# Attention messages as per-head products, and sort masks and local indices read from PSUM

## The chip, the cores and the metric

The kernel runs on one core of a Trainium2 chip. The metric is the device time of one execution in microseconds (us), the median of several runs. PE is the matrix engine, DVE the vector engine, ACT the scalar engine, POOL the GpSimd engine, SP the engine that issues most plain DMAs.

## What is computed

The reference chains four graph layers over 3125 nodes of 256 features and 50,000 edges. Only the first one, a graph attention with four heads, and the sorting of edges that goes with it, is touched here.

```python
h = (x @ W).reshape(n, NHEAD, OUT_FEATS)          # 4 heads of 64 features
e = h_l[row] + h_r[col]
e = jnp.where(e > 0, e, ALPHA * e)
m = jax.ops.segment_max(e, row, num_segments=n)
ex = jnp.exp(e - m[row])
denom = jax.ops.segment_sum(ex, row, num_segments=n)
att = ex / (denom[row] + 1e-16)
msg = att[:, :, None] * h[col]                    # each head's 64 features times one number per edge
out = jax.ops.segment_sum(msg, row, num_segments=n)
```

The three later layers sum messages over the other end of the edges, `dst`, and one of them also needs the weighted degree of each node.

## The kernel before

Nodes lie in 25 tiles (`T`) of 125 (`P`); edges are sorted by the tile of their node into 220 units (`UNITS`) of two groups (`G`) of 128 edges. Each phase is a software pipeline over units: the helper `turns` calls a `step(v, r, on)` for every engine, written out in full for the first units (80 in the maxima, 128 in the attention) and as a hardware loop for the rest. Every engine runs its own stream in the written order, and semaphores tie the streams together. Three parts matter.

**The maxima (`maxima`, about 380 to 1040 us).** For each unit POOL gathers rows of `rows_h` by an indirect DMA (line 655, two per unit), SP writes them out to `spill`, ACT adds scores to a one-hot matrix, PE transposes, and DVE takes maxima (line 1158) and folds them into `MX` (line 1165). Beside the first 80 units, DVE does a piece of the counting sort of the edges by `dst` per unit: `sort_beside(v)`. `mask_tiles` writes, for each of the 25 tiles, which of the 400 edges of a partition (`EC`) belong to it; `scan` turns a mask into running counts; `place` adds the tile's base and multiplies by the mask; `gather_ranks` adds the 25 results up (line 934); `find_places` and `pass_thresholds` follow.

**The attention (`attention`, about 1049 to 1640 us).** ACT reloads a unit from `spill` by DMA. DVE adds the finished sums of an older unit (`accumulate`, line 1095), makes one-hot matrices (line 1083), computes the scores in three small operations (lines 1223, 1228, 1242, 1248), and in `weigh(g)` (line 1233) multiplies the gathered features of a group, 256 numbers per edge, with the four attention numbers of that edge. PE needs DVE's scores and messages and ACT's exponentials to make the sums, and DVE needs PE's sums two steps on. `degrees` (lines 1186 to 1193) builds, beside the first 120 units or so, one-hot matrices for 20 chunks of 20 columns of edges, from which PE counts the degrees.

**The scatter (`scatter_records`, line 634).** While the attention runs, POOL writes the edges' records into `by_dst` with 400 indirect DMAs, of which each sends 125 records to the places that the sort found. When all have landed, SP reads the headers back (`DH<-by_dst`), and only then can DVE write the index list `DIDX` (line 1288) with which POOL gathers for the next phase. Before that line stands, in DVE's stream, the end of the attention: `add_attention` and the projection `l1a` (lines 1013 and 1285). So the next phase starts when both the scatter's list and the attention's rows are there.

Of the kernel before, what the change touches and what calls it, by code (L numbers as in the profile page):

```python
# [20 lines left out]
ALU = mybir.AluOpType  # L21
# [104 lines left out]
def build(nc, x, src, dst, edge_attr_3, edge_attr_64, edge_weight, L0_gnn_W, L0_gnn_a_l, L0_gnn_a_r,  # L126
# [15 lines left out]
    with ExitStack() as ctx:  # L142
# [713 lines left out]
        def _(dve):  # L856
# [257 lines left out]
            def sort_beside(v):  # L1114

                if v == 0:
                    find_tiles("dst")
                elif v in (1, 2):
                    mask_tiles(halves[v - 1])
                elif 3 <= v < 3 + T:  # L1120
                    ins = scan(v - 3)
                    if v == 2 + T:
                        link(ins)
                        count_tiles()
                elif v == 36:
                    find_bases(1)
                elif 37 <= v < 37 + T:
                    ins = place(v - 37)
                    if v == 36 + T:
                        link(ins)  # L1130
                elif v in (62, 63):
                    link(gather_ranks(halves[v - 62], (rank, adjust)[v - 62]))
                elif v == 64:
                    find_places("dst")
                elif v == 65:
                    link(dve.memset(tile_f[:, :], 0.0))
                elif 66 <= v < 74:
                    pass_thresholds(1 + (v - 66) * 3, 4 + (v - 66) * 3)
                elif v == 74:
                    link(dve.tensor_copy(DTILE[:, :], tile_f[:, :]))  # L1140
                elif v == 75:
                    link(split(link, head[:, :, 2], [weight_parts[:, k, :] for k in range(3)], at_row))

            link(dve.memset(MX[:, :], -BIG))

            def maxima(v, r, on):
# [5 lines left out]
                if isinstance(v, int) and v < MHEAD:  # L1152
                    sort_beside(v)
# [27 lines left out]
            def degrees(c, second):  # L1181

                o, cols = c % 2, slice(c * CJ, (c + 1) * CJ)
                if not second:
                    wait_past(dve, deg_taken, c - 1)
                    dve.tensor_tensor(deg_own[:, o, :, :], IOTA[0:P, 0:P].unsqueeze(1).broadcast_to([P, CJ, P]),
                                      head[:, cols, 0].unsqueeze(2).broadcast_to([P, CJ, P]), ALU.is_equal)
# [8 lines left out]
            def close_degrees():  # L1196
# [9 lines left out]
                dve.sem_inc(deg_final, 1)  # L1206

            def attention(v, r, on):
# [21 lines left out]
                def weigh(g):  # L1230

                    k = r % RING
                    return dve.tensor_tensor(
                        msg[:, k, g, 0:D].rearrange("p (h f) -> p h f", h=HEADS),
                        gat[:, k, g, 0:D].rearrange("p (h f) -> p h f", h=HEADS),
                        msg[:, k, g, D:AW].unsqueeze(2).broadcast_to([128, HEADS, HD]), ALU.mult)
# [541 lines left out]
```

## Time and profile before

| what | value |
|---|---|
| time before, median of 3 runs (lowest to highest) | 6081.26 us (6068.0 to 6082.4) |
| the profiled execution's own time | 6075.32 us |
| its span in the profile | 6073.5 us |
| DVE busy over the span | 4167.2 us (69%) |
| POOL busy over the span | 3714.4 us (61%) |
| PE busy over the span | 4177.0 us (69%) |

No engine is busy all the time, since phases with different limits follow each other. The page of the profile gives sums over the whole execution; what sets the time of a phase is read from the rows in order of time. A row of a timeline gives start and duration in us, the engine, the line, what is written and read, and in brackets how long the engine sat idle before and on what. Two operations of one engine can overlap in these rows, because the tail of one runs while the next has started: how much room an operation takes in its engine's stream is the distance from its start to the next start.

### The profile page before, as it was taken

What the parts mean: (1) busy time and instruction counts of PE and PEld (TensorE: products, weight loads), DVE (VectorE), ACT (ScalarE), POOL (GpSimd) and SP (SyncE); (2) the same over time, 40 slices, a digit from 0 to 9 for tenths busy, and PEclk for the clock granted to TensorE, in tenths of its full rate; (3) what the DMA queues carried; (4) which work ended last, traced back from release to release, by engine and by line L of the source; (5) the groups of instructions that cost most, each with busy time, mean ns of one, the idle gap of its engine ahead of it and who ended that gap; (6) DMA issues with size and microseconds to landing.
All of it is one profiled execution on the core that took longest, in us unless ns stands there. A gap on an engine that the chain in (4) does not pass through costs nothing.

```text
span 6073.5 us, 105272 instructions
## 1 busy us (share of the span) xinstructions
PE 4177.0 (69%) x20572; PEld 2899.7 (48%) x20573; DVE 4167.2 (69%) x13820; ACT 2165.8 (36%) x6376; POOL 3714.4 (61%) x3670
## 2 busy tenths in 40 slices
PE   4765675678646666767377776777767777777774
PEld 3225564555435544444254444555545555555553
DVE  8998776987745555333566556777767777777766
ACT  1037896333322222000011111455524555245552
POOL 3766675887847773777357770577705776067750
PEclk6775565877778786666599998999989999899997
DMA  6125677556576664333345551466615667066660
GB/s 200 18 71 170 185 213 158 133 135 150 132 107 183 184 183 97 105 105 105 49 107 131 131 122 25 124 181 181 172 31 152 182 181 162 25 175 180 181 141 21
DMA packets 630843, 802.98 MB, mean 132 GB/s; under 512 B 314149, under 2 KB 469144, under 8 KB 630709
## 3 DMA queue, kind: packets, MB, share of 16 engines
q0 software_dynamic: 172672, 419.96, 28.6%
q1 hardware_dynamic: 393244, 294.45, 17.0%
q10 hardware_dynamic: 64792, 87.10, 5.2%
q8 instruction: 45, 0.74, 0.1%
q14 instruction: 90, 0.73, 0.0%
HBM read 638.15 MB, written 160.78 MB: 132 GB/s over the span
## 4 chain that ended last, share of the span: by engine, by line
DVE 26%; POOL 25%; issue 22%; DMA 12%; PE 6%; DVEq 6%; ACT 3%; SPq 0%; ACTq 0%; POOLq 0%
POOL gat L655 16%; POOL by_dst L634 8%; DMA gat<-rows,DIDX 7%; DVE msg L1472 5%; DVE small L1464 5%; DVEq L352 3%; PE ps L1547 2%; ACT small L847 2%; PE ps L1601 2%; DVE wide L1158 2%; DVE KEEP L1068 1%; DMA gat<-rows_h,SIDX 1%; DMA spill<-gat 1%; DVE KEEP L1066 1%; DVE KEEP L1065 1%
## 5 line engine op out<-in xcount | busy, mean ns | idle before, releaser
L655 POOL DMA_INDIRECT gat<-rows,DIDX x2640 | 2510.7, 951 | 1672.4 <-issue 716.2
L1095 DVE TENSOR_TENSOR ACC<-ps,ACC 125x256 f32 (+2 forms) x1540 | 635.2, 412 | 833.0 <-PE ps L1601 552.9
L1601 PE MATMUL ps<-msg,ohw 128*125 128x258 f32 (+1 forms) x3520 | 1013.0, 413 | 12.3 <-ACT ohw L837 10.8
L1601 PE MATMUL ps<-gat,oh 128*125 128x256 f32 x1760 | 712.9, 548 | 430.2 <-DMA gat<-rows,DIDX 245.5
L1601 PEld LDWEIGHTS ps<-gat,oh 128*125 128x125 f32 x1760 | 421.6, 264 | 641.0 <-issue 328.3
L1601 PEld LDWEIGHTS ps<-msg,ohw 128*125 128x125 f32 x3520 | 642.6, 203 | 96.5 <-ACT ohw L837 14.8
L1735 PE MATMUL ps<-BT,DH 125*128 x1320 | 368.2, 279 | 445.5 <-DVE msg L1472 305.2
L774 ACT ACTIVATE msg<-oh,gat 128x125 f32<-128x125 f32 x1760 | 522.5, 385 | 304.8 <-DMA gat<-rows_h,SIDX 206.9
L634 POOL DMA_INDIRECT by_dst<-BT x400 | 541.4, 1353 | 145.9 <-issue 120.4
L655 POOL DMA_INDIRECT gat<-rows_h,SIDX x440 | 448.6, 1020 | 226.9 <-issue 114.7
L1620 PE MATMUL ps<-IDENT,msg 128*125 128x128 f32 x1760 | 416.7, 412 | 238.5 <-DVE MX L1165 153.1
L837 ACT ACTIVATE ohw<-DH,small 128x125 f32<-128x125 bf16 x1320 | 454.5, 392 | 340.8 <-DVE small L1459 340.8
L843 ACT ACTIVATE msg<-msg 128x512 f32<-128x512 f32 x660 | 415.7, 630 | 431.8 <-DVE msg L1472 431.8
L1620 PEld LDWEIGHTS ps<-IDENT,msg 128*125 128x125 f32 x1760 | 360.9, 304 | 294.4 <-ACT msg L774 149.5
L1464 DVE BATCH_NORM_STATS2 small<-msg 128x6 f32<-128x256 f32 x1320 | 494.0, 416 | 2.1 <-ACT msg L843 2.1
L1472 DVE TENSOR_TENSOR msg<-ps,gat 128x512 f32<-128x512 f32 x660 | 445.3, 675 | 45.2 <-DMA gat<-rows,DIDX 42.2
L1735 PEld LDWEIGHTS ps<-BT,DH 125*128 125x128 bf16 x1320 | 129.5, 98 | 718.0 <-issue 709.5
L1083 DVE TENSOR_SCALAR oh<-IOTA,DH 128x125 f32<-128x125 f32 x1320 | 379.3, 345 | 0.3 <-issue 0.3
L1736 PE MATMUL ps<-BT,DH 125*128 x1320 | 366.8, 278 | 0.0
L1738 PE MATMUL ps<-SH,DH 96*128 96x256 bf16 x1320 | 364.4, 276 | 0.0
L1737 PE MATMUL ps<-KEEP,DH 125*128 x1320 | 362.5, 275 | 0.0
L1601 PE MATMUL ps<-msg,oh 128*125 128x256 f32 x880 | 254.7, 414 | 147.8 <-DVE msg L1368 80.7
(272 smaller groups left out, 6902.5 us busy)
## 6 DMA issues: line engine op xcount, KB each, us to landing
DH<-turned_of SPq DMA_DIRECT2D x660, 192.0 KB, 2.7
spill<-gat SPq DMA_DIRECT2D x220, 260.0 KB, 2.9
gat<-spill ACTq DMA_DIRECT2D x220, 260.0 KB
gat<-rows,DIDX POOLq DMA_INDIRECT x2640
turned_of<-msg SPq DMA_DIRECT2D x220, 192.0 KB, 2.5
by_dst<-msg SPq DMA_DIRECT2D x20, 792.0 KB, 17.4
ohT<-by_dst SPq DMA_DIRECT2D x220, 64.0 KB
BT<-in_edge_attr SPq DMA_DIRECT2D x50, 250.0 KB
```

Source lines behind the costliest of these rows:

```text
L634: pool.indirect_dma_start(by_dst, bass.IndirectOffsetOnAxis(ap=place_of["dst"][:, k:k + 1], axis=0), record[:, r, j, :], None).then_inc(sc ...
L655: pool.indirect_dma_start(gat[:, r, g, 0:width], None, table, bass.IndirectOffsetOnAxis(ap=index[:, v * G + g:v * G + g + 1], axis=0)).the ...
L774: ins = act.activation(cand[:, r % 2, h, g, :], oh[:, r, g, 0:P], ACT.Identity, bias=gat[:, r, g, D + h:D + h + 1])
L837: ins = act.activation(ohw[:, o % 2, g, :], tring[:, k, g * 128:g * 128 + P], ACT.Copy, scale=small[:, 8 + o * 2 + g:9 + o * 2 + g])
L843: act.activation(msg[:, o, :, 0:D], msg[:, o, :, 0:D], ACT.Relu).then_inc(msg_relu, 1)
L1083: ins = dve.tensor_scalar(dest[:, r, g, 0:P], (IOTAB if dest is ohb else IOTA)[:, 0:P], head_[:, bass.ds(col, 1)], None if scale is None e ...
L1095: dve.tensor_tensor(A[:, bass.ds(t * aw, width)], psum[6 + r % 2][0:P, 0:width], A[:, bass.ds(t * aw, width)], ALU.add).then_inc(acc_done, 1)
L1464: ins = dve.bn_stats(small[:, 16 + g * 6:22 + g * 6], msg[:, o, g, 0:D])
L1472: dve.tensor_tensor(msg[:, o, :, 0:D], psum[2 + o % 2][:, :].rearrange("p (g f) -> p g f", g=G), gat[:, o, :, 0:D], ALU.add).then_inc(msgs, 1)
L1601: ins = pe.matmul(psum[6 + r % 2][0:P, 0:width], lhs(g), rhs(g), start=(g == 0), stop=(g == G - 1))
L1620: ins = pe.transpose(psum[2 + 2 * (r % 2) + h // 2][0:P, (h % 2) * 256 + g * 128:(h % 2) * 256 + g * 128 + 128], cand[:, r % 2, h, g, :], ...
L1735: pe.matmul(place, own_T, BTB[0:P, bass.ds(t * 2 * D, D)], start=True, stop=False)
```

## The change

The messages of `weigh(g)` are written as four operations per group, one per head of 64 features, each with its attention number as an operand per partition. In the sort, the 25 masks are no longer built at once in SBUF: each is made in PSUM one unit before it is used, once for its scan and once more for its `place`, and the sum over the 25 results comes in five pieces of five tiles. The local indices that `degrees` compares against are copied once to PSUM and read there.

```diff
-                elif v in (1, 2):
-                    mask_tiles(halves[v - 1])
-                elif 3 <= v < 3 + T:
-                    ins = scan(v - 3)
...
+            def mask_in_psum(t):
+                return ca.mark(dve.tensor_scalar(psum[6 + t % 2][0:P, 0:EC], bucket, IOTA[0:P, t:t + 1], None, ALU.is_equal))
...
+                if 2 <= v < 2 + T:
+                    t = v - 2
+                    ca.await_(masked)
+                    ins = dve.tensor_tensor_scan(half_of(t)[1], ones_row, psum[6 + t % 2][0:P, 0:EC], 0.0,
+                                                 ALU.mult, ALU.add)
...
-                elif 37 <= v < 37 + T:
-                    ins = place(v - 37)
...
+                if 38 <= v < 38 + T:
+                    t = v - 38
+                    ca.await_(masked)
+                    prefix = half_of(t)[1]
+                    ins = dve.scalar_tensor_tensor(prefix, prefix, base[:, t:t + 1], psum[6 + t % 2][0:P, 0:EC],
+                                                   ALU.add, ALU.mult)
...
-                elif v in (62, 63):
-                    link(gather_ranks(halves[v - 62], (rank, adjust)[v - 62]))
-                elif v == 64:
+                if 1 <= v < 1 + T:
+                    return mask_in_psum(v - 1)
+                if 37 <= v < 37 + T:
+                    return mask_in_psum(v - 37)
+                if 64 <= v < 69:
+                    i = v - 64
+                    prefix = KEEP[:, i * 5 * EC:(i + 1) * 5 * EC] if i < 3 else ACC[:, (i - 3) * 5 * EC:(i - 2) * 5 * EC]
+                    link(dve.tensor_reduce(adjust if i else rank, prefix.rearrange("p (t j) -> p j t", j=EC), AX_X, ALU.add))
+                    if 0 < i < 4:
+                        link(dve.tensor_tensor(rank, rank, adjust, ALU.add))
+                elif v == 69:
                     find_places("dst")
...
                     dve.tensor_tensor(deg_own[:, o, :, :], IOTA[0:P, 0:P].unsqueeze(1).broadcast_to([P, CJ, P]),
-                                      head[:, cols, 0].unsqueeze(2).broadcast_to([P, CJ, P]), ALU.is_equal)
+                                      psum[4][0:P, cols].unsqueeze(2).broadcast_to([P, CJ, P]), ALU.is_equal)
...
+            link(dve.tensor_copy(psum[4][0:P, 0:EC], head[:, :, 0]))
...
                     k = r % RING
-                    return dve.tensor_tensor(
-                        msg[:, k, g, 0:D].rearrange("p (h f) -> p h f", h=HEADS),
-                        gat[:, k, g, 0:D].rearrange("p (h f) -> p h f", h=HEADS),
-                        msg[:, k, g, D:AW].unsqueeze(2).broadcast_to([128, HEADS, HD]), ALU.mult)
+                    for h in range(HEADS):
+                        ins = dve.tensor_scalar(msg[:, k, g, h * HD:(h + 1) * HD], gat[:, k, g, h * HD:(h + 1) * HD],
+                                                msg[:, k, g, D + h:D + h + 1], None, ALU.mult)
+                    return ins
```

The steps after `find_places` (thresholds, copy of the table) move five units on, and the split of the weights moves from unit 75 to unit 63.

In DVE's stream at the start of the maxima, this is what stood there before: one-hot matrices (line 1149), the two builds of all masks (line 900), the first scan (line 910), then a maximum.

```order
L1149 TENSOR_SCALAR oh<-IOTA,SH 128x125 x2
L900 TENSOR_TENSOR DH<-IOTA,Y 125x6000
L1149 TENSOR_SCALAR oh<-IOTA,SH 128x125 x2
L900 TENSOR_TENSOR ACC<-IOTA,Y 125x4000
L1149 TENSOR_SCALAR oh<-IOTA,SH 128x125 x2
L910 SCALAR_TENSOR_TENSOR KEEP<-Y,DH 125x400
L1158 TENSOR_REDUCE wide<-ps 125x2 x2
```

And at the same place of the changed kernel, where line 1166 makes the one-hot matrices, line 1115 a mask and line 1124 the scan:

```order
L1166 TENSOR_SCALAR oh<-IOTA,SH 128x125 x2
L1115 TENSOR_SCALAR ps<-Y,IOTA 125x400
L1166 TENSOR_SCALAR oh<-IOTA,SH 128x125 x2
L1124 SCALAR_TENSOR_TENSOR KEEP<-Y,ps 125x400
L1115 TENSOR_SCALAR ps<-Y,IOTA 125x400
L1166 TENSOR_SCALAR oh<-IOTA,SH 128x125 x2
L1124 SCALAR_TENSOR_TENSOR KEEP<-Y,ps 125x400
L1115 TENSOR_SCALAR ps<-Y,IOTA 125x400
L1176 TENSOR_REDUCE wide<-ps 125x2 x2
```

The two large builds are gone; every unit with a scan now has one operation on 400 columns more, and the units with a `place` likewise.

In DVE's stream in a unit of the attention, from the first small operation to the next unit's `accumulate`, before:

```order
L1223 TENSOR_TENSOR small<-ps,gat 128x8
L1083 TENSOR_SCALAR oh<-IOTAB,SH 128x125 x2
L1228 SCALAR_TENSOR_TENSOR small<-small 128x8
L1233 TENSOR_TENSOR msg<-gat,msg 128x256
L1242 TENSOR_TENSOR small<-small,ps 128x8
L1233 TENSOR_TENSOR msg<-gat,msg 128x256
L1248 TENSOR_SCALAR small<-small 128x8
L352 TENSOR_LOAD STILE
L1095 ISA
L1095 TENSOR_TENSOR ACC<-ps,ACC 125x260
```

And now, with the messages at line 1254:

```order
L1243 TENSOR_TENSOR small<-ps,gat 128x8
L1083 TENSOR_SCALAR oh<-IOTAB,SH 128x125 x2
L1248 SCALAR_TENSOR_TENSOR small<-small 128x8
L1254 TENSOR_SCALAR msg<-gat,msg 128x64 x4
L1262 TENSOR_TENSOR small<-small,ps 128x8
L1254 TENSOR_SCALAR msg<-gat,msg 128x64 x4
L1268 TENSOR_SCALAR small<-small 128x8
L352 TENSOR_LOAD STILE
L1095 ISA
L1095 TENSOR_TENSOR ACC<-ps,ACC 125x260
```

Nothing changes its place; two operations of 256 columns have become eight of 64.

## Rows read from the trace of the kernel before

**Rows 1.** Chain that ended last, in order of time: start, us, what.
```profile
1717.24 35.07 DMA DH<-by_dst
```

**Rows 2.** Timeline of DVE, the list of the next phase.
```profile
1752.33 0.56 DVE L1288 CAST DIDX<-DH 128x440 int32<-128x440 f32 x1 [39.24 <-DMA DH<-by_dst]
```

**Rows 3.** Line 634: duration ns min/median/max, first and last start us.
```profile
L634 POOL DMA_INDIRECT by_dst<-BT x400: 1182/1189/3815, 1038.4 to 1710.6; - x134
```

**Rows 4.** Costliest groups: count | busy us, mean ns of one | idle before.
```profile
L634 POOL DMA_INDIRECT by_dst<-BT x400 | 541.4, 1353 | 145.9 <-issue 120.4
```

**Rows 5.** Timeline of all engines around one chunk of degrees.
```profile
1100.36 2.75 DVE L1186 TENSOR_TENSOR KEEP<-IOTA,BT 125x2500 bf16<-125x2500 f32 x1
1100.42 3.75 POOL L634 DMA_INDIRECT by_dst<-BT  x1 [0.30 <-issue]
```

**Rows 6.** Busy us and instructions in two stretches: PE, PEld, DVE, ACT, POOL, clock, DMA.
```profile
1049.00:1415.00 366.00, 267.03 (x1940) 194.72 (x1941) 325.16 (x1254) 116.28 (x388) 302.92 (x208) 0.76 0.57 136
1415.00:1640.00 225.00, 184.01 (x1092) 125.39 (x1090) 163.16 (x824) 82.25 (x274) 177.49 (x145) 0.81 0.64 153
```

**Rows 7.** Line 1248, once per unit, in the first stretch of the attention.
```profile
L1248 DVE TENSOR_SCALAR small<-small x129: 156/164/381, 1049.3 to 1414.5; 128x8 f32<-128x8 f32 x129
```

**Rows 8.** Line 1248 in the second stretch.
```profile
L1248 DVE TENSOR_SCALAR small<-small x91: 155/164/376, 1417.3 to 1635.6; 128x8 f32<-128x8 f32 x91
```

**Rows 9.** Timeline of DVE, one unit of the attention.
```profile
1458.72 0.43 DVE L1095 TENSOR_TENSOR ACC<-ps,ACC 125x260 f32 x1 [0.22 <-PE ps L1601]
...
1459.14 0.67 DVE L1083 TENSOR_SCALAR oh<-IOTAB,SH 128x125 bf16<-128x125 bf16 x2
...
1459.54 0.42 DVE L1233 TENSOR_TENSOR msg<-gat,msg 128x256 f32<-128x256 f32 x1
1459.87 0.15 DVE L1242 TENSOR_TENSOR small<-small,ps 128x8 f32<-128x8 f32 x1
...
1460.28 0.16 DVE L1248 TENSOR_SCALAR small<-small 128x8 f32<-128x8 f32 x1
1460.61 0.43 DVE L1095 TENSOR_TENSOR ACC<-ps,ACC 125x260 f32 x1 [0.17 <-PE ps L1601]
```

**Rows 10.** Timeline of DVE in another unit, with line 1083 stretched.
```profile
1440.65 0.81 DVE L1083 TENSOR_SCALAR oh<-IOTAB,SH 128x125 bf16<-128x125 bf16 x2
...
1441.06 0.43 DVE L1233 TENSOR_TENSOR msg<-gat,msg 128x256 f32<-128x256 f32 x1
1441.51 0.16 DVE L1242 TENSOR_TENSOR small<-small,ps 128x8 f32<-128x8 f32 x1
```

**Rows 11.** Groups by line and shape: busy us, mean ns of one.
```profile
L1233 DVE TENSOR_TENSOR msg<-gat,msg 128x256 f32<-128x256 f32 x440 | 181.9, 417 | 0.0
...
L1495 DVE TENSOR_SCALAR KEEP<-KEEP 125x256 f32<-125x256 f32 x15 | 4.4, 294 | 0.5
...
L1489 DVE TENSOR_SCALAR KEEP<-ACC 125x256 f32<-125x256 f32 x15 | 4.5, 349 | 0.6 <-DVE ACC L1095 0.6
```

**Rows 12.** Timeline of all engines, maxima with `place` (line 931).
```profile
538.48 0.47 DVE L1149 TENSOR_SCALAR oh<-IOTA,SH 128x125 f32<-128x125 f32 x2
...
538.87 0.63 DVE L931 SCALAR_TENSOR_TENSOR KEEP<-KEEP,base,DH 125x400 f32<-125x400 f32 x1
...
539.41 1.28 DVE L1158 TENSOR_REDUCE wide<-ps 125x2 f32<-125x512 f32 x2
...
541.75 0.62 DVE L931 SCALAR_TENSOR_TENSOR KEEP<-KEEP,base,DH 125x400 f32<-125x400 f32 x1
```

**Rows 13.** Timeline of DVE, maxima with `scan` (line 910).
```profile
430.44 0.98 DVE L910 TENSOR_TENSOR_SCAN KEEP<-Y,DH 125x400 f32<-125x400 f32 x1
...
433.65 0.98 DVE L910 TENSOR_TENSOR_SCAN KEEP<-Y,DH 125x400 f32<-125x400 f32 x1
```

**Rows 14.** Chain that ended last, in order of time, the two mask builds.
```profile
389.91 6.10 DVE DH L900
396.51 4.24 DVE ACC L900
```

More of the change, by code:

```diff
@@ L1112, in _, with sort_beside @@
             link(dve.tensor_scalar(LOC, LOC, -1.0, None, ALU.add))
-            def sort_beside(v):
+            def mask_in_psum(t):
+                return ca.mark(dve.tensor_scalar(psum[6 + t % 2][0:P, 0:EC], bucket, IOTA[0:P, t:t + 1], None, ALU.is_equal))
+            def sort_beside(v, masked):
                 if v == 0:
                     find_tiles("dst")
-                elif v in (1, 2):
-                    mask_tiles(halves[v - 1])
-                elif 3 <= v < 3 + T:
-                    ins = scan(v - 3)
-                    if v == 2 + T:
+                if 2 <= v < 2 + T:
[3 more added lines that the diff above has]
+                                                 ALU.mult, ALU.add)
+                    if t == T - 1:
@@ L1123, in sort_beside @@
                         link(ins)
                         count_tiles()
-                elif v == 36:
+                if v == 36:
                     find_bases(1)
-                elif 37 <= v < 37 + T:
-                    ins = place(v - 37)
-                    if v == 36 + T:
-                        link(ins)
-                elif v in (62, 63):
-                    link(gather_ranks(halves[v - 62], (rank, adjust)[v - 62]))
-                elif v == 64:
+                if 38 <= v < 38 + T:
[4 more added lines that the diff above has]
+                                                   ALU.add, ALU.mult)
+                    if t == T - 1:
+                        link(ins)
@@ L1134, in sort_beside @@
                     find_places("dst")
-                elif v == 65:
+                elif v == 70:
                     link(dve.memset(tile_f[:, :], 0.0))
-                elif 66 <= v < 74:
-                    pass_thresholds(1 + (v - 66) * 3, 4 + (v - 66) * 3)
-                elif v == 74:
+                elif 71 <= v < 79:
+                    pass_thresholds(1 + (v - 71) * 3, 4 + (v - 71) * 3)
+                elif v == 79:
                     link(dve.tensor_copy(DTILE[:, :], tile_f[:, :]))
-                elif v == 75:
+                elif v == 63:
@@ L1142, in sort_beside @@
                     link(split(link, head[:, :, 2], [weight_parts[:, k, :] for k in range(3)], at_row))
+            mask_sent = None
             link(dve.memset(MX[:, :], -BIG))
@@ L1152, in maxima @@
                 if isinstance(v, int) and v < MHEAD:
-                    sort_beside(v)
+                    nonlocal mask_sent
+                    mask_sent = sort_beside(v, mask_sent)
                 if on(3):
```

## The prediction

> **What bounds the kernel now.** I read the chain of waits first, in order of time, around the place where the attention hands over to the next phase. There the path is the scatter, then one DMA: the headers come back from `by_dst` in 35.07 us [rows 1]. The timeline of DVE shows the same from its side: the cast that makes `DIDX` starts at 1752.33 after 39.24 us of waiting for that DMA [rows 2]. So DVE had ended the attention, its sums and the projection `l1a` by 1713.1, and everything on that path may come up to 39 us later at no cost. Behind the hand-over nothing is changed, so what counts is when line 1288 can run.
>
> The other path is POOL's. The 400 scatters run from 1038.4 to 1710.6, one at a time; the median takes 1.189 us [rows 3], the mean 1.353 [rows 4]. The difference times 400 is 66 us in which scatters stood still. The timeline around a chunk of degrees shows on what: a scatter that starts 0.06 us after line 1186 lasts 3.75 us, and it ends about 1.1 us after that 2.75 us operation does [rows 5]. Line 1186 reads two operands from SBUF. The Trainium skill, SBUF — State Buffer, section Who interferes with whom, has it so: a DVE instruction with two SBUF inputs contends with a GpSimd instruction that reads SBUF; by that rule, the trace agrees.
>
> In the attention DVE is the busiest engine by far in the first stretch: 325 of 366 us, and 163 of 225 us in the second [rows 6]. 129 units pass in the first (2.85 us each) [rows 7] and 91 in the second (2.4 us) [rows 8]. One undisturbed unit in DVE's stream takes 1.63 us of work, from 1458.72 to 0.07 after the start of line 1248, and is followed by a wait for PE's sums, 1.89 from start to start [rows 9]. DVE's own work is thus a little short of the period.
>
> **The messages.** Removed: two operations on 256 columns, each of which takes 0.33 us of the stream (1459.54 to 1459.87) [rows 9]. Added: eight on 64 columns. The trace has none of this shape, so I work it out from neighbours. Line 1149 is also a `tensor_scalar` from SBUF to SBUF in f32 with an operand per partition, on 125 columns, and two of them take 0.39 us, 0.195 each [rows 12]. On 256 columns a `tensor_scalar` with a constant lasts 294 ns against 417 for a `tensor_tensor`; the operand per partition makes 349 of the 294 [rows 11]. The 123 ns between the first two say that the `tensor_scalar` goes through its columns at about half the time per column, 0.5 ns. Hence 64 columns: 0.195 - 61 x 0.0005 = 0.163 us. The lower bound leaves out the operand's 0.055: 0.11. The upper bound is the 125-column price itself, 0.195. I take 0.163, since only the column count is stretched. Per unit that is 8 x 0.163 - 2 x 0.33 = +0.64 us (bounds +0.22 and +0.90); DVE's work becomes 2.27 us, more than today's undisturbed period.
>
> **What POOL does to these operations.** In one unit the two operations of line 1083 last 0.67 together, in another 0.81, and this is a scatter in progress holding up their end. But the stream behind is hardly touched: in the first, line 1242 still starts 0.33 after line 1233 [rows 9], in the second 0.45 after it, 0.12 late [rows 10]. With eight more operations of that kind in a row a meeting is the rule and no longer the exception. A scatter starts every 1.5 us, so 1.5 of them per unit of 2.4; if a little over half cost 0.12, a unit pays 0.10 more. Bounds: nothing, and the whole stretch of 0.4 (0.81 over the undisturbed two in 0.41, the latter an estimate from 2 x 0.16 of room and a tail) for each. I take 0.10, as both rows show the stream going on.
>
> Growth of the first stretch: 128 x 0.74 = 95 us, less the 41 us in which DVE idles there [rows 6], which are waits for PE that shrink as DVE gets slower: 54. Second: 91 x 0.64 = 58, and 6 for the meetings until the scatters end, less half of its 62 us of idle time [rows 6], since the other half lies at the heads of the hardware loop, where no longer unit fills it: 33. Together 87 us (bounds: 25 with the cheap operations, 150 with nothing hidden).
>
> **The masks.** In the maxima the units with a scan follow each other in 3.21 us [rows 13], those with a `place` in 2.88 [rows 12]; the two operations differ by 0.35 in duration (0.98 against 0.63) and the periods by 0.33, so DVE's own stream sets the pace here and each addition counts in full. A mask is 400 columns with an operand per partition, written to PSUM; the nearest row is `place` itself, which takes 0.54 of the stream (538.87 to 539.41) [rows 12]. If it ran at half the time per column it would be 0.33. I take 0.54, twice 25 of them: +27. Removed are the two builds on the path, 6.10 and 4.24 [rows 14]: -10. The sum over the tiles reads the same 10,000 numbers in five pieces and needs three more additions, and the copy of the local indices is one more: +2. The maxima end 19 us later (bounds 8 and 22), and scatters and attention start that much later.
>
> **The degrees in PSUM.** One operand of line 1186 moves to PSUM; its length stays, 2.75 us, as line 1095, which also reads one operand from PSUM, costs like line 1233, which doesn't (0.43 on 260 columns against 0.42 on 256) [rows 9]. What it gives is on POOL: of the 66 us of waits up to 20 x 2.56 = 51 belong to it, and part of the rest to line 1233; lines 1189 and 1192, which go on reading two SBUF operands, keep theirs. I take 50 us off the scatters.
>
> **The sum.** Scatters: +19 - 50 = 31 us earlier. Attention: +19 + 87 = 106 later, less the 39 of slack [rows 2]: line 1288 runs 67 us later. The gain on the scatters buys nothing, because what is late next is the attention's end. Against the profiled execution's own 6075.3 that gives 6142; the median of the runs is 6 us above that execution, so 6148.
>
> **The rivals.**
> *The scatters were the path and the messages are nearly free: faster.* If the attention grew by nothing, its end would bind at 19 - 39 = -20 and the scatters at -31: 20 us faster, 6061. For it speaks that the scatters are on the path now [rows 1] and lose 66 us. It decides at a growth of the attention under 20 us, 0.09 us per unit; even the lowest price of the operation gives +0.22 of work per unit, and only DVE's idle time could swallow it. 0.08.
> *A wash.* At 0.11 us per operation the growth is 28 us in the first stretch and 20 in the second, nearly all inside the idle time; with the maxima's +19 within the slack, the time stays at 6061 to 6099, about 6081. 0.12.
> *DVE really waits for POOL.* Each scatter holds DVE for the whole 0.4 us: 0.6 per unit. First stretch 128 x 1.24 - 41 = 118, second 58 + 60 x 0.6 - 31 = 63, with 19 and less 39: 161 later, 6242. Against it stands that in rows 9 and 10 later operations start on time or 0.12 late. The Trainium skill, same page and section, says of an operation in a 2-port mode and GpSimd that the one that comes second fully blocks; by that rule this rival would be the forecast. 0.12.
> *One column per cycle.* If pieces of 64 columns don't get the half time per column, an operation takes about 0.195, +0.90 per unit: 115 - 41 + 82 - 31 = 125, with 19 and less 39: 105 later, 6186. 0.10.
> *As forecast*, 6105 to 6175: 0.58.
>
> **The numbers.** 0.3% is 18 us, about what a measurement can tell from no change. Faster 0.08 and same 0.12 are the first two rivals, slower 0.80 the rest. The range leaves out about one in ten at each end: it goes from 6085, inside the wash, to 6225, short of the full block.
>
> **What would show it.** Right: the groups show eight operations of 64 columns per unit with 0.16 us from start to start; line 1248's first and last starts lie some 85 us further apart; no scatter lasts over 2.5 us and their mean falls to about 1.23; the idle time before the `DIDX` cast goes from 39 us to nearly nothing, as the headers are there first; the first attention unit starts 15 to 22 us later. Wrong: an operation of 64 columns at 0.1 us or less, or a DVE that still waits for the headers; then the time is near 6060 to 6080. If the eight operations take 0.2 us or more each from start to start, POOL blocks them and the time goes beyond 6200.

## The result: slower by 1.4%, and the profile after

The changed kernel takes 6163.60 us in the median (6162.57 to 6165.37, 4 runs) against 6074.63 (6066.1 to 6082.4, 4 runs) for the kernel before: a ratio of 1.0143, with a 95% interval of 1.013 to 1.0157. The profiled execution has a span of 6161.4 us, 87.9 more than before, and nearly all of it stands at one place. The cast that makes `DIDX` (line 1308 now) starts at 1838.96 instead of 1752.33, 86.6 later, and from there on the program is the same, moved.

(Lines after the diff are numbered anew: 1233 is 1254, 1242 is 1262, 1248 is 1268, 1186 is 1204, 1288 is 1308, 1601 is 1621, 1644 is 1664; the mask in PSUM is line 1115, `place` 1135.)

The timeline of DVE has the cast, with no idle time in brackets, where [rows 2] had 39.24 us. The timeline of the DMA queue has the issue of the header list, and the list of DMA issues its size and the time to landing:

```profile
1838.96 0.55 DVE L1308 CAST DIDX<-DH 128x440 int32<-128x440 f32 x1
```

```profile
1669.87 0.64 SPq L501 DMA_DIRECT2D DH<-by_dst  x1
```

```profile
DH<-by_dst SPq DMA_DIRECT2D x1, 1760.0 KB, 44.9
```

The list was issued at 1717.24 before [rows 1]. Now it lands at about 1715, some 124 us before it is read. The path has gone from POOL to DVE. Why it is issued sooner shows in line 634: duration min/median/max, first and last start.

```profile
L634 POOL DMA_INDIRECT by_dst<-BT x400: 1182/1187/1669, 1059.5 to 1666.7; - x134
```

The longest scatter is 1.67 us where [rows 3] had 3.82, and the 400 take 607 us from first to last instead of 672. The attention starts 22.5 later than in [rows 7] and takes much longer. These are the groups in the order of [rows 7, 8], and the windows in the order of [rows 6] (length, then PE, PEld, DVE, ACT and POOL busy, granted clock, DMA share, GB/s):

```profile
L1268 DVE TENSOR_SCALAR small<-small x129: 151/160/534, 1071.9 to 1504.3; 128x8 f32<-128x8 f32 x129
...
L1268 DVE TENSOR_SCALAR small<-small x91: 151/168/534, 1506.6 to 1761.5; 128x8 f32<-128x8 f32 x91
```

```profile
1072.00:1504.00 432.00, 299.86 (x1940) 213.97 (x1940) 406.12 (x2017) 115.55 (x385) 345.94 (x283) 0.70 0.55 128
1504.00:1761.00 257.00, 201.47 (x1082) 135.23 (x1082) 218.41 (x1360) 80.67 (x271) 130.70 (x110) 0.71 0.66 131
1072.00:1761.00 689.00, 501.33 (x3021) 349.20 (x3022) 624.54 (x3375) 196.22 (x656) 476.64 (x392) 0.70 0.59 129
```

The first 129 units take 432.4 us from first to last start (365.1 before), the rest to the last start 257.1 (221.1). The sum of the hand-over is: 22.5 later start, 103.3 longer attention, less 39.2 of idle time used up, gives 86.6. What makes the attention longer is one unit of DVE's stream, with a chunk of degrees behind it:

```profile
1459.52 0.42 DVE L1095 TENSOR_TENSOR ACC<-ps,ACC 125x260 f32 x1
1459.86 0.16 DVE L1243 TENSOR_TENSOR small<-ps,gat 128x8 f32<-128x8 f32 x1
1459.93 0.41 DVE L1083 TENSOR_SCALAR oh<-IOTAB,SH 128x125 bf16<-128x125 bf16 x2
1460.25 0.16 DVE L1248 SCALAR_TENSOR_TENSOR small<-small 128x8 f32<-128x8 f32 x1
1460.33 0.74 DVE L1254 TENSOR_SCALAR msg<-gat,msg 128x64 f32<-128x64 f32 x4
1460.98 0.16 DVE L1262 TENSOR_TENSOR small<-small,ps 128x8 f32<-128x8 f32 x1
1461.05 0.76 DVE L1254 TENSOR_SCALAR msg<-gat,msg 128x64 f32<-128x64 f32 x4
1461.74 0.53 DVE L1268 TENSOR_SCALAR small<-small 128x8 f32<-128x8 f32 x1
1461.81 2.75 DVE L1204 TENSOR_TENSOR KEEP<-IOTA,ps 125x2500 bf16<-125x2500 f32 x1
```

From 1460.33 to 1460.98 the four message operations take 0.65 us of the stream, 0.163 each, where one product took 0.33 [rows 9]. The unit's work is 2.29 us (1459.52 to 1461.81). (The small operations of the scores are four, lines 1243, 1248, 1262 and 1268; the description of the kernel before lists four lines too, but says three.) And the degrees at 1461.81, which last until 1464.56, no longer hold up a scatter: POOL's timeline has three that run beside them, all of the plain length, where [rows 5] had one of 3.75.

```profile
1461.10 1.20 POOL L634 DMA_INDIRECT by_dst<-BT  x1 [0.30 <-issue]
1462.60 1.19 POOL L634 DMA_INDIRECT by_dst<-BT  x1 [0.30 <-issue]
1464.09 1.18 POOL L634 DMA_INDIRECT by_dst<-BT  x1 [0.30 <-issue]
```

In the maxima a unit with a `place` now takes 3.42 us (521.66 to 525.08) instead of 2.88 [rows 12], and its mask 0.54 of it (522.19 to 522.73):

```profile
521.66 0.61 DVE L1135 SCALAR_TENSOR_TENSOR KEEP<-KEEP,base,ps 125x400 f32<-125x400 f32 x1
522.19 0.63 DVE L1115 TENSOR_SCALAR ps<-Y,IOTA 125x400 f32<-125x400 f32 x1
522.73 1.27 DVE L1176 TENSOR_REDUCE wide<-ps 125x2 f32<-125x512 f32 x2
...
525.08 0.61 DVE L1135 SCALAR_TENSOR_TENSOR KEEP<-KEEP,base,ps 125x400 f32<-125x400 f32 x1
```

### The profile page after: what moved, and what is told of

Read it like the earlier page. It is cut to its first block, busy times and chain, and to the rows that moved or that the text cites. A ratio compares the mean times of both kernels' runs of the same rounds, so it can differ in the third digit from the quotient of the medians.

```text
span 6161.4 us, 106647 instructions
## 1 busy us (share of the span) xinstructions
PE 4227.4 (69%) x20572; PEld 2928.3 (48%) x20573; DVE 4327.9 (70%) x15195; ACT 2167.2 (35%) x6376; POOL 3632.5 (59%) x3670
## 4 chain that ended last, share of the span: by engine, by line
DVE 36%; issue 21%; POOL 14%; DMA 10%; PE 9%; DVEq 7%; ACT 3%; ACTq 0%; SPq 0%; POOLq 0%
POOL gat L655 14%; DMA gat<-rows,DIDX 7%; DVE msg L1492 5%; DVE small L1484 5%; PE ps L1621 4%; DVEq L352 4%; DVE wide L1176 4%; DVE msg L1254 3%; PE ps L1567 3%; ACT small L847 2%; DVE KEEP L1068 1%; DVE oh L1083 1%; DVE oh L1166 1%; DVE KEEP L1066 1%; DMA turned_of<-msg 1%
## 5 line engine op out<-in xcount | busy, mean ns | idle before, releaser
L1621 PE MATMUL ps<-msg,ohw 128*125 128x258 f32 (+1 forms) x3520 | 1050.1, 425 | 11.3 <-ACT ohw L837 9.9
L1621 PEld LDWEIGHTS ps<-msg,ohw 128*125 128x125 f32 x3520 | 661.8, 209 | 101.3 <-ACT ohw L837 14.3
L655 POOL DMA_INDIRECT gat<-rows_h,SIDX x440 | 418.5, 951 | 276.3 <-ACT msg L774 113.2
L634 POOL DMA_INDIRECT by_dst<-BT x400 | 486.7, 1217 | 137.4 <-issue 121.3
```

The costliest lines, as they stand in the source:

```text
L634: pool.indirect_dma_start(by_dst, bass.IndirectOffsetOnAxis(ap=place_of["dst"][:, k:k + 1], axis=0), record[:, r, j, :], None).then_inc(sc ...
L655: pool.indirect_dma_start(gat[:, r, g, 0:width], None, table, bass.IndirectOffsetOnAxis(ap=index[:, v * G + g:v * G + g + 1], axis=0)).the ...
L1621: ins = pe.matmul(psum[6 + r % 2][0:P, 0:width], lhs(g), rhs(g), start=(g == 0), stop=(g == G - 1))
```

## The experiments: the change taken apart

My theory: two paths end at the cast, the scatters with their list and DVE's attention; the masks move both by some 20 us, the degrees in PSUM shorten the first, the messages lengthen the second. Four kernels share a chip and 18 runs of the kernel before (median 6071.88).

**Messages alone.** The kernel before with only this edit:

```diff
-                    return dve.tensor_tensor(
...
-                        msg[:, k, g, D:AW].unsqueeze(2).broadcast_to([128, HEADS, HD]), ALU.mult)
+                    for h in range(HEADS):
+                        ins = dve.tensor_scalar(msg[:, k, g, h * HD:(h + 1) * HD], gat[:, k, g, h * HD:(h + 1) * HD],
+                                                msg[:, k, g, D + h:D + h + 1], None, ALU.mult)
```

> The kernel before with the messages alone written per head (masks, sort and degrees as before). My theory (the messages' extra stream of DVE is the whole loss): first to last start of the row that ends a unit's scores grows by 85 to 105 us, the cast into DIDX starts 85 - 39 = 46 to 105 - 39 = 66 us later and has no idle time ahead of it, so the time is 6121 to 6141 against 6075. The scatters lose what they waited for the old 256-column products: some 15 us shorter, which buys nothing. Rival (the attention grew because of what stands beside the messages: the copy and the PSUM operand of the degrees, the later start, a lower granted clock of TensorE from other causes): the attention grows by less than 50 us here and the time is 6100 or less. Rival (the growth is in the maxima's masks and their aftermath): no change, 6075.

Measured: 6136.14 us, ratio 1.0108 (1.0091 to 1.0125). The scores' row goes from 1049.5 to 1746.5, 697 us, 111 longer than before and somewhat above the range that I gave; the cast has no idle time ahead of it:

```profile
1825.87 0.54 DVE L1288 CAST DIDX<-DH 128x440 int32<-128x440 f32 x1
```

111 less 39 is 72, and the cast is 73.5 later, of the 86.6 of the whole change. So the messages alone make most of the loss. (The attention is 7 us longer here than in the changed kernel; why isn't known.) The scatters take 648 us from first to last start, 24 less than before. The time grew by less than the cast moved, 64 us in the medians, as the part behind the cast took 4310 us in this profiled execution, 4321 in the kernel before and 4322 in the changed one. The program is the same there, and single executions of the kernel before differ by up to 22 us in all, so 10 us of such a difference can't be read as an effect.

**Degrees alone.** The kernel before with

```diff
-                                  head[:, cols, 0].unsqueeze(2).broadcast_to([P, CJ, P]), ALU.is_equal)
+                                  psum[4][0:P, cols].unsqueeze(2).broadcast_to([P, CJ, P]), ALU.is_equal)
...
+            link(dve.tensor_copy(psum[4][0:P, 0:EC], head[:, :, 0]))
```

> The kernel before with the local indices of the degrees copied to PSUM alone. My theory (the scatters waited for the two-SBUF operand products of the degrees, and the scatters are the path of before by 39 us): scatters take 30 to 45 us less in all, none longer than 2.5 us; the attention keeps its length; the cast into DIDX starts 30 to 39 us earlier, the idle time ahead of it falls to nothing or a few us: 6036 to 6045 against 6075. Rival (the waits belong to all operations of two SBUF operands alike, the 440 messages above all, and degrees are only the ones seen): scatters lose under 15 us, time 6060 to 6070. Rival (scatters that are faster start sooner and take as much from the attention's transfers and DVE): no change.

Measured: 6043.19 us, ratio 0.9955 (0.9939 to 0.9972): faster than both kernels. Line 634 and the cast:

```profile
L634 POOL DMA_INDIRECT by_dst<-BT x400: 1182/1187/1667, 1037.3 to 1666.0; - x134
```

```profile
1722.64 0.55 DVE L1290 CAST DIDX<-DH 128x440 int32<-128x440 f32 x1 [11.39 <-DMA DH<-by_dst]
```

The last scatter starts 44.5 us earlier, the cast only 29.7. The attention is as long as before (583.7 from first to last score). The list now needs longer on its way, 53.5 us to landing against 35.1 [rows 1], and 18 us of the gain go there. The DMA issues between 1669 and 1722 show what is new beside it; between 1717 and 1752 of the kernel before the list was the only one issued.

```profile
rows<-Y ACTq DMA_DIRECT2D x25, 125.0 KB
DH<-by_dst SPq DMA_DIRECT2D x1, 1760.0 KB, 53.5
```

**Masks alone**: the changed kernel's `sort_beside` (its lines are in the diff of the change) with messages and degrees put back:

```diff
-                                  psum[4][0:P, cols].unsqueeze(2).broadcast_to([P, CJ, P]), ALU.is_equal)
+                                  head[:, cols, 0].unsqueeze(2).broadcast_to([P, CJ, P]), ALU.is_equal)
...
-            link(dve.tensor_copy(psum[4][0:P, 0:EC], head[:, :, 0]))
...
-                    for h in range(HEADS):
...
+                    return dve.tensor_tensor(
```

> The kernel before with masks, scan and sums of the sort rewritten with PSUM alone (messages and degrees as before). My theory (DVE's stream sets the pace of the maxima): the last start of the maxima's one-hots, the first scatter and the first attention unit come 19 to 23 us later, nothing else moves: 6094 to 6098 against 6075. Rival (the maxima's later end is partly made up in the attention or in the slack ahead of the headers): 6080 or less. The header list is on the path here, and it is as late as the first scatter is, so I give this rival little.

Measured: 6090.06 us, ratio 1.0028 (1.0018 to 1.0039): 18 us by the medians, just under the 19 to 23 that I expected. In the profiled execution, which is the longest of its nine runs, the attention starts 20.2 later and POOL's scatters 19.7 later; they also take 17 us more from first to last than before, since POOL once waited 20.1 us for a single DMA that the records name `rows<-Y`. Whether the shorter runs had that wait isn't known.

**All but the messages**: the changed kernel with the 256-column product put back:

```diff
-                    for h in range(HEADS):
...
+                    return dve.tensor_tensor(
...
+                        msg[:, k, g, D:AW].unsqueeze(2).broadcast_to([128, HEADS, HD]), ALU.mult)
```

> The changed kernel with its messages put back to one product of 256 columns (masks, sort and degrees stay in PSUM). My theory of two paths: the maxima end 22 later; scatters are then 22 later and 30 to 45 shorter, the attention 22 later and as long as before with 39 of slack, so the later of the two binds: -8 to -17 us against before, 6058 to 6067. Against the changed kernel about 100 us less. Rival (the attention's growth has causes beside the messages, such as degrees in PSUM or the clock): the attention is longer than before's by 20 us or more, and the time is over 6080.

Measured: 6056.38 us, ratio 0.9973 (0.9964 to 0.9983), just under my range, 16 us faster than before.

```profile
1743.67 0.55 DVE L1308 CAST DIDX<-DH 128x440 int32<-128x440 f32 x1 [13.07 <-DMA DH<-by_dst]
```

The cast is 8.7 us earlier than before, which is the lower edge of the 8 to 17 that I expected; the rest of the gain of the profiled execution (18.5 us) stands behind the cast, in the part with the same program. The attention takes 582.2 us. With this, masks and degrees are shown not to lengthen it, and the 107 us between this kernel and the changed one belong to the messages.

## What an operation costs, and how much of it counts

Three more versions of the messages in the changed kernel (before on this chip: 6088.70, so ratios are what compares):

Pairs, 128 columns an operation and four per unit:

```diff
-                    for h in range(HEADS):
+                    for h in range(0, HEADS, 2):
-                        ins = dve.tensor_scalar(msg[:, k, g, h * HD:(h + 1) * HD], gat[:, k, g, h * HD:(h + 1) * HD],
+                        ins = dve.tensor_scalar(msg[:, k, g, h * HD:(h + 2) * HD], gat[:, k, g, h * HD:(h + 2) * HD],
```

> The changed kernel with its messages written as four operations of 128 columns in place of eight of 64: heads 0 and 1 both take head 0's probability, heads 2 and 3 head 2's, so the messages of heads 1 and 3 are not the reference's. It tells the number of operations from the number of columns. My theory (most of an operation's price is fixed, the columns go at about 0.5 ns each): an operation takes 0.162 + 64 x 0.0005 = 0.194 us from start to start, a unit pays 4 x 0.194 - 2 x 0.33 = +0.12 over the old messages instead of +0.64; 26 us of work, of which part goes into DVE's idle time: the attention 10 to 25 us longer than with the old messages, 85 to 95 shorter than in the changed kernel, and since the header list has 13 us of lead there, the time is 6056 to 6070. Rival (a column costs a full nanosecond also here, and 64 columns are cheap because they are short): 0.226 each, +0.24 per unit, the attention 35 to 50 longer, 6078 to 6095.

Half, the second group by one product of 256 columns:

```diff
+                    if g:
+                        return dve.tensor_tensor(
...
                     for h in range(HEADS):
```

> The changed kernel with only the first group's messages per head; the second group's are again one product of 256 columns. Half the dose: 0.32 us more DVE work per unit than with the old messages, 70 us in all. Theory one (DVE's idle time is swallowed first, then each microsecond counts): 103 us of idle time in the attention with the old messages against 65 with the new says that some 38 to 50 can be swallowed, so the attention is 20 to 32 us longer than with the old messages: the time 6070 to 6080. Theory two (each microsecond of DVE work counts by the same share, the waits for PE shrinking in proportion): half of the 107 us between the two, 50 to 57 longer, and with 13 us of lead of the header list the time is 6095 to 6101.

Sixteen, 32 columns an operation:

```diff
-                    for h in range(HEADS):
+                    for h in range(2 * HEADS):
+                        part = slice(h * HD // 2, (h + 1) * HD // 2)
```

> The changed kernel with each message operation cut in two: sixteen of 32 columns per unit, the same products. My theory: an operation of 32 columns takes 0.147 us from start to start, a unit 16 x 0.147 = 2.35 instead of 1.30, so 1.05 more; DVE is idle for little of the attention by now (some 65 us in 690), so 175 to 230 us longer, 6340 to 6395. Rival (the price is columns and the meetings with the scatters, not the count): under 80 us longer.

Measured ratios: pairs 1.0003 (0.9993 to 1.0012), half 1.0069 (1.0053 to 1.0084), sixteen 1.0408 (1.0389 to 1.0427; 6333.70 us, 245 above the kernel before as measured beside it, where the changed kernel was 89 above). The distances from start to next start, medians over the operations of the attention, are 0.196 us for 128 columns, 0.163 for 64 and 0.146 for 32: 0.13 us that each operation pays whatever its size, and 0.5 ns per column. The rate that I took from two 256-column rows holds down to 32. In pairs two operations take 0.39 us (1461.00 to 1461.39), and in another unit, beside a scatter that started at 1467.30, 0.51 (1467.99 to 1468.50):

```profile
1461.00 0.47 DVE L1254 TENSOR_SCALAR msg<-gat,msg 128x128 f32<-128x128 f32 x2
1461.39 0.15 DVE L1262 TENSOR_TENSOR small<-small,ps 128x8 f32<-128x8 f32 x1
...
1467.99 0.59 DVE L1254 TENSOR_SCALAR msg<-gat,msg 128x128 f32<-128x128 f32 x2
1468.50 0.14 DVE L1262 TENSOR_TENSOR small<-small,ps 128x8 f32<-128x8 f32 x1
```

And in sixteen, eight take 1.17 us:

```profile
1459.66 1.25 DVE L1255 TENSOR_SCALAR msg<-gat,msg 128x32 f32<-128x32 f32 x8
1460.83 0.16 DVE L1269 TENSOR_SCALAR small<-small 128x8 f32<-128x8 f32 x1
```

The attention of each, as windows (first to last score):

```profile
1070.00:1652.00 582.00, 443.50 (x3021) 316.41 (x3022) 480.67 (x2064) 196.33 (x656) 464.71 (x370) 0.78 0.61 147
```

```profile
1072.00:1688.00 616.00, 469.12 (x3022) 329.53 (x3022) 522.05 (x2502) 195.82 (x657) 472.43 (x392) 0.75 0.62 143
```

```profile
1074.00:1725.00 651.00, 482.00 (x3022) 337.37 (x3022) 562.41 (x2721) 196.14 (x658) 484.57 (x392) 0.74 0.63 136
```

```profile
1072.00:1921.00 849.00, 586.17 (x3022) 397.31 (x3022) 830.36 (x5132) 196.34 (x658) 476.10 (x392) 0.57 0.49 105
```

In this order: old messages, pairs, half, sixteen; the changed kernel (689 us) stands above between the last two. DVE's idle time, the length less its busy time, is 101, 94, 89, 64 (changed) and 19 us. My first theory for the half dose, that idle time is swallowed first, fell: half the messages cost 69 us, not 20 to 32, and the second half 38. The share theory (50 to 57) was nearer and also too low. Pairs missed upwards, 34 against 10 to 25, for two reasons. I had priced them by the plain distance, but the mean distance is 0.215 us where the median is 0.196: the 48 operations that meet no scatter take 0.196 or less, and some of those that meet one hold the stream up. Their stream is 39 us longer than that of the old products, and not 26. And of 41 us more busy time only 7 went into idle time. The sixteen came out at 159 us more attention where I had 175 to 230, as there 45 of the 64 idle us were used up after all.

One thing in these rows moves against DVE's idle time. TensorE does the same 3022 matmuls in each, and is busy with them for 443.5, 469, 482, 501 and 586 us, at granted clocks of 0.78, 0.75, 0.74, 0.70 and 0.57, between its two levels (1.2 GHz is 0.5, 2.4 GHz is 1). The longer the attention takes in these five, the lower is the clock, and the slower come the sums that DVE waits for: the four matmuls of a scatter take 1.10 us in this row of the changed kernel, where the granted clock is 1.00, and 2.10 in the rows at 1299.82 below, where it is 0.50.

```profile
1460.26 1.10 PE L1621 MATMUL ps<-msg,ohw 128*125 128x260 f32 x4
```

It needn't be DVE that makes the attention long: in the next kernel DVE is busy for only 438 of 649 us, and the clock is 0.71. That the clock is why so little idle time was swallowed fits the order of the five kernels. It isn't shown by an experiment that holds the clock.

## What keeps DVE waiting: three misses

**ScalarE takes a share.** The kernel of the degrees alone, with the second group's messages as four ScalarE activations:

```diff
+                    act.wait_ge(probs, v - 2)
+                    for h in range(HEADS):
+                        ins = act.activation(msg[:, o, 1, h * HD:(h + 1) * HD], gat[:, o, 1, h * HD:(h + 1) * HD],
+                                             ACT.Copy, scale=msg[:, o, 1, D + h:D + h + 1])
+                    ins.then_inc(shares, 1)
```

> The kernel before with the local indices of the degrees in PSUM, and with the second group's messages made by ScalarE as four activations of 64 columns with the probability as their scale; DVE keeps the first group's product of 256 columns. With the degrees in PSUM alone the header list is the later path by 11 us (DVE idles 11.4 ahead of the cast). Theory one (the attention goes by DVE's stream): DVE is relieved of 0.33 us per unit and the scatters of half their meetings with the products, some 8 us; the attention gets 20 to 45 us shorter, the header list 8 earlier: 6030 to 6037, the scatters being the path. Rival (ScalarE becomes the pace: 3 operations of 0.98 us per unit in all, and four more of about 0.3 and a wait for the probabilities make 2.3 or more, beside units of 2.4 to 2.85 now, and the probabilities' way through ScalarE gets longer): the attention 20 us or more longer, 6050 to 6090.

Measured: 6107.32 us, ratio 1.0036 (1.0022 to 1.005). DVE was busy for 438 us, 43 less than in the kernel of the degrees alone, and the attention took 649 where that one has 584. The rival held in its mechanism, and 65 us longer was more than its time allowed for. The copy that makes `ohw` (line 801 there) stands behind the four activations on ScalarE, and TensorE's scatter waits for it, 88 us in 140 waits:

```profile
1299.77 0.81 ACT L796 ACTIVATE msg<-gat,msg 128x64 f32<-128x64 f32 x3
...
1300.48 0.40 ACT L801 ACTIVATE ohw<-oh 128x250 f32<-128x250 bf16 x1
...
1300.93 2.10 PE L1608 MATMUL ps<-msg,ohw 128*125 128x260 f32 x4 [0.69 <-ACT ohw L801]
```

So the attention doesn't go by DVE's stream alone, and I looked for a loop between the engines. In the changed kernel TensorE waits 133 times for DVE's last operation of a unit (the waits of TensorE over the attention: us in total, times, longest):

```profile
PE ps L1664 <- DVE small L1268: 168.9, 133, 3.5
```

**The copy first; the scatter first; both in the degrees' kernel.**

On ScalarE:

```diff
+                if on(4):
+                    wait_past(act, part_ready, v - 4 - 1)
+                    act.activation(ohw[:, r % 2, :, :], ohb[:, (r + 4) % OHS, :, :], ACT.Copy).then_inc(ohw_ready, 1)
                 if on(3):
                     o = (r + 1) % RING
                     act.wait_ge(scores, v - 2)
...
-                if on(4):
```

> The changed kernel with one move on ScalarE: the copy of the one-hots that TensorE scatters with stands ahead of the exponential (and its wait for DVE's scores), not behind it. It asks what keeps DVE idle for the remaining 93 us (after each unit's last operation, its own 0.07 included) that the messages did not swallow. Theory one (a loop over two units: DVE's last operation of a unit releases the small products of TensorE's next turn, line 1664, and the scatter of the unit stands behind these in TensorE's queue, so the copy on ScalarE is in time anyway, as in the unit where it starts at 1200.76 and the scatter at 1201.41): 0 to 10 us shorter, 6150 to 6165. Theory two (the scatter waits for that copy): the attention 25 to 60 us shorter, 6100 to 6138.

And with it on TensorE:

```diff
+                if on(5):
+                    o = (r + 3) % RING
+                    pe.wait_ge(ohw_ready, v - 4)
+                    scatter(0, v - 5, o, lambda g: ohw[:, o % 2, g, :], lambda g: msg[:, o, g, :], AW, msgs, v - 4)
                 if on(2):
                     o = (r + 2) % RING
                     pe.wait_ge(ohT_ready, v - 1)
...
-                if on(5):
```

> As the run with the copy moved ahead, and TensorE's order within a turn changed too: the scatter of a unit stands first, ahead of the small products (which wait for DVE's last operation of the unit) and the transposes. Theory one (the loop over two units): the scatter starts 0.7 to 1.3 us sooner in each turn and DVE's wait for the sums (line 1095) mostly goes; DVE's own stream is left, 2.57 us in a plain unit: the attention 40 to 65 us shorter than the changed kernel's, 6098 to 6125. Theory two (DVE waits because TensorE is slow at the lower granted clock, whatever the order, as it works 501 of 689 us there): under 15 us shorter.

Both moves in the kernel with the degrees alone:

> The kernel before with the local indices of the degrees in PSUM and with the two moves of order (ScalarE's copy first, TensorE's scatter first); messages and masks as before. With the degrees in PSUM alone DVE idles 11.4 us for the header list, so the scatters are the path and the attention may end up to 11 us sooner for nothing: however much the attention gains (up to 100 us by the loop), the time falls by at most what the header list gains. Theory one: the attention is 40 to 100 us shorter, the list's last scatter within 10 us of 1666, and its 1.76 MB come back sooner since the attention's reloads are over: 6025 to 6040. Theory two (no loop): attention as long as before, time 6043.

Measured ratios: 1.0151 (1.0136 to 1.0167; 6167.76 us), 1.0275 (1.0259 to 1.0291; 6245.27) and 1.0163 (1.015 to 1.0177; 6174.36). The first is no change from 1.0143, as theory one had it, though without the gain that it allowed. The other two are far worse than before the moves: their attention takes 774.5 and 720.3 us, 85 and 137 longer than without the moves, where theory one had it at least 40 shorter. What I had not followed is one more step round: with the scatter first the transposes come late, ScalarE's copy of them (line 787) stands in front of the `ohw` copy, and the next scatter waits for that one. In the second kernel the scatter waits for that copy in 166 of the 220 units. From one scatter's start (1299.82) to the next (1303.14) 3.32 us pass, which is the median of all units too:

```profile
1299.82 2.10 PE L1621 MATMUL ps<-msg,ohw 128*125 128x260 f32 x4 [0.77 <-ACT ohw L790]
...
1301.91 0.45 PE L1653 MATMUL ps<-IDENTB,oh 128*125 128x128 bf16 x2
...
1302.40 0.38 ACT L787 ACTIVATE ohT<-ps 125x256 bf16<-125x256 bf16 x1 [2.54 <-PE ps L1653]
...
1302.68 0.40 ACT L790 ACTIVATE ohw<-oh 128x250 f32<-128x250 bf16 x1
...
1303.14 2.10 PE L1621 MATMUL ps<-msg,ohw 128*125 128x260 f32 x4 [0.77 <-ACT ohw L790]
```

**The release alone**, with no order changed:

```diff
-                    wait_past(pe, scores, v - 3)
+                    if not isinstance(v, int) or v > 3:
+                        pe.wait_ge(chain_u, UNITS + (v - 3) * 3)
```

> The changed kernel in its own order of work, with one wait of TensorE relaxed: the small products of the next turn (line 1664) wait for the subtraction of line 1262, the last reader of their PSUM tile, and no longer for line 1268, which comes after the second group's four products. In a plain unit that is 0.80 us earlier (four operations at 0.163 and the subtraction's own step). Theory one (a loop over two units: line 1268, TensorE's small products, transposes, scatter, line 1095 and DVE's unit behind it; it is what keeps DVE idle, 93 us of start-to-start time after line 1268, 16 of them its own): the loop gets 0.8 shorter for two units, up to 0.4 per unit, so most of the 77 us goes: attention 35 to 70 shorter, 6093 to 6128. Theory two (TensorE is late by its own work at the lower granted clock, and the release doesn't matter): under 12 us shorter, 6151 to 6164. The moves of order before it made things worse by a new wait (ScalarE's copy behind TensorE's late transposes); this one moves nothing.

Measured: 6155.67 us, ratio 1.0129 (1.0107 to 1.015), which can't be told from 1.0143; the attention takes 688.9 us against 689.6. TensorE's waits ahead of the small products (line 1665 there) fell from 168.9 to 88.9 us, and another took their place:

```profile
PE ps L1665 <- DVE small L1262: 88.9, 56, 2.8
...
PE ps L1621 <- ACT ohw L795: 69.1, 135, 1.1
```

The copy stands behind the exponential, and that waits for line 1268, so DVE's last operation holds the scatter by two ways at once. Moving the copy took one away, the release the other, and each alone gave nothing. Both together, with TensorE's order kept, were not tried: whether the loop is the cause of the remaining idle time stays open, and so does the part of the clock.

## The prediction, point by point

- *The direction and its reason* held: the messages are the loss, the cast's 39 us of idle time are gone, and the faster scatters bought nothing in this kernel. The wash and the faster rival fell with the 64-column price.
- *The time*, 6148 forecast and 6163.6 measured, lies inside 6105 to 6175. The growth was missed by more, 67 forecast and 89 measured by the medians. I had added 6 us because the median of the kernel before lay that far above its profiled execution; in the changed kernel the two are equal within 0.4 us.
- *0.163 us per operation* is the measured median, and the runs with 128 and 32 columns show the rate behind it, which rules out the rival of one column per cycle. The working, 0.195 - 61 x 0.0005, gives 0.1645, so the last digit was luck; it is worth less than 3 us over the attention.
- *POOL's part, 0.10 per unit*, was too high. The mean distance over the message operations is 0.170 against the median of 0.163, so eight pay 0.06 (the old products paid 0.01 of it already). The stretched tails are there (0.53 of line 1268 at 1461.74, a 0.16 operation), with the next start 0.07 behind. This rules out the rival that predicted 6242. The Trainium skill, SBUF — State Buffer, section Who interferes with whom, says that of a 2-port DVE operation and GpSimd the second fully blocks; here the tail is held up but the stream goes on, and the measurement decides.
- *Growth of the attention, 87 us*: measured 103. This is the term that was mis-sized, and in it the part for idle time. In the first stretch DVE's busy time grew by 81 us (406.12 less 325.16) where I had 95, but the idle time fell only from 41 to 26, where I had let all of it vanish; two errors of opposite sign left 67 for 54. In the second stretch 36 for 33. Over both I had 159 us of work less 72 of idle time, and the traces show 139 less 37: that the sum came so near is partly luck. (The upper bound of 150 "with nothing hidden" should have been these 159.)
- *Maxima, 19 us later*: the attention starts 22.5 later. The mask's 0.54 was exact; the rest of the sort was 3 to 4 us dearer than my -8. The measured delay is half a microsecond beyond the upper bound of 22.
- *Scatters 50 us shorter*: 65, with a mean of 1217 ns. The kernel with the degrees alone puts 43 of it on the local indices (its first to last start is 629 us, against 672). The other 22 came with the messages: with the old messages and all else changed it is 629 too, with the new ones 607. I had given line 1233 only a share of the rest. The same section of the Trainium skill has it that two SBUF inputs on DVE contend with a GpSimd instruction that reads SBUF; the trace agrees, as moving one of them to PSUM took every scatter over 2.5 us away.
- *The sum*: 67 predicted, 86.6 measured: 16 from the attention and 3.5 from the maxima.

## What to carry to other kernels

Before splitting an operation, price the split by the distance between starts and not by the duration: four pieces of 64 columns cost 0.65 us where one product of 256 cost 0.33, though the pieces run at twice the rate. Of edits that come as a bundle, ask which of the paths into the next hand-over each one touches: here one line (the local indices in PSUM) was worth 29 us alone, while in the bundle its list lay ready 124 us before it was read, since another edit had moved the path. (The bundle without that line wasn't run.) Where engines wait for each other in turns, idle time is not a reserve that new work uses up first, and before an order is changed, every queue of the round has to be followed to its end.

## What was not expected of the hardware

- The header list, 1.76 MB in one DMA, took 35.1 us alone, 44.9 beside the attention's reloads in the changed kernel and 53.5 beside 25 stores of rows: in the kernel of the degrees alone, 18 of the 44.5 us won on the scatters were given back so.
- With eight short operations per unit beside the scatters on POOL, DVE's stream loses 7 ns per operation on average, though single operations show up to 0.53 us for 0.16. With four operations of 128 columns it loses 19 ns per operation, with sixteen of 32 columns 1.
- The same 3022 matmuls took from 443.5 to 586.2 us of TensorE's busy time, the more the longer the attention around them; in the second stretch of the kernel with sixteen operations the granted clock was 0.50, the lower of its levels:

```profile
1604.00:1921.00 317.00, 250.35 (x1082) 159.44 (x1082) 301.05 (x2089) 80.58 (x273) 50.46 (x43) 0.50 0.46 89
```
